# A four-layer graph network: the first 64 tiles of the relation passes read raw input rows, and GpSimd adds the divided sums

**Trace summary.** How to read it: one execution, slowest core, us unless ns; L and a number is a source line. 1 busy time by engine, 2 the same in 40 slices (tenths; PEclk the granted TensorE clock), 3 DMA queues, 4 the chain that set the end, 5 groups by cost and what they waited for, 6 DMA issues and landing times. The chain is left out here.

```text
span 5738.5 us, 103900 instructions
## 1 busy us (share of the span) xinstructions
PE 3026.3 (53%) x15482; PEld 2374.8 (41%) x15483; DVE 2857.6 (50%) x9679; ACT 817.2 (14%) x1685; POOL 3949.1 (69%) x4098
## 2 busy tenths in 40 slices
PE   3666666667333333653333335333333556666667
PEld 2444445444333333433333334333333434445555
DVE  5777777765333333433333335333333546565656
ACT  3222222214000000110000003000000322222220
POOL 3777777721777777657777775777777577777772
PEclk8777777779555655775565657655656655555555
DMA  3222222214222222432222222222222211111111
GB/s 91 54 54 54 53 54 53 54 34 176 56 56 56 56 56 56 154 118 56 56 56 56 56 55 84 56 56 56 56 56 56 52 30 30 30 30 30 30 30 34
DMA packets 283259, 334.74 MB, mean 58 GB/s; under 512 B 163225, under 2 KB 202343, under 8 KB 282663
## 3 DMA queue, kind: packets, MB, share of 16 engines
q0 software_dynamic: 130816, 244.32, 18.1%
q1 hardware_dynamic: 142646, 83.05, 4.7%
q10 hardware_dynamic: 9216, 2.38, 0.2%
HBM read 259.48 MB, written 67.79 MB: 57 GB/s over the span
## 5 line engine op out<-in xcount | busy, mean ns | idle before, releaser
L819 PE MATMUL ps<-s_mat,rows 128*128 128x128 f32 x4992 | 1156.3, 422 | 1777.2 <-DMA rows<-tab_rel,idx_slot 1170.3
L652 POOL DMA_INDIRECT rows<-tab_gat,idx_slot x1664 | 1653.8, 994 | 625.2 <-issue 572.3
L652 POOL DMA_INDIRECT rows<-tab_rel,idx_slot x1616 | 1524.7, 944 | 770.5 <-issue 764.4
L819 PEld LDWEIGHTS ps<-s_mat,rows 128*128 128x128 f32 x4992 | 1063.5, 322 | 1874.2 <-issue 1771.9
L833 DVE TENSOR_TENSOR acc<-acc,ps 128x128 f32 x2496 | 720.0, 288 | 1847.3 <-PE ps L819 1479.3
L652 POOL DMA_INDIRECT rows<-tab_typ,idx_slot x808 | 762.4, 944 | 290.0 <-issue 288.5
L1487 ACT ACTIVATE g_dist<-ps,neg_p 128x512 f32<-128x512 f32 x416 | 285.8, 687 | 1462.8 <-PE ps L1432 1397.5
L826 DVE TENSOR_TENSOR s_mat<-ps,dst_rel 128x512 f32<-128x512 f32 x624 | 423.3, 684 | 40.0 <-ACT acc L948 28.4
L739 PE MATMUL ps<-s_mat,g_weighted 128*128 128x128 f32 x1792 | 439.2, 422 | 0.0
L739 PEld LDWEIGHTS ps<-s_mat,g_weighted 128*128 128x128 f32 x1792 | 376.2, 310 | 94.0 <-issue 94.0
L702 DVE TENSOR_SCALAR s_mat<-iota,dst_rel 128x128 f32<-128x128 f32 x1600 | 364.3, 290 | 0.0
(11 more groups left out here) (201 smaller groups left out, 2972.2 us busy)
## 6 DMA issues: line engine op xcount, KB each, us to landing
rows<-tab_rel ACTq DMA_DIRECT2D x3072, 0.5 KB
rows<-tab_rel SPq DMA_DIRECT2D x3072, 0.5 KB
rows<-tab_gat,idx_slot POOLq DMA_INDIRECT x1664
rows<-tab_rel,idx_slot POOLq DMA_INDIRECT x1616
tab_rel<-p_stage SPq DMA_DIRECT2D x50, 512.0 KB
tab_rel<-s_stage SPq DMA_DIRECT2D x50, 512.0 KB, 3.0
rows<-tab_typ SPq DMA_DIRECT2D x1536, 0.5 KB
rows<-tab_typ ACTq DMA_DIRECT2D x1536, 0.5 KB
```

What stands on the lines that cost most here:

```text
L652: nc.gpsimd.indirect_dma_start(out=rows[:, j, 0:width], out_offset=None, in_=table[:, :], in_offset=bass.IndirectOffsetOnAxis(ap=idx_slot[ ...
L819: last = nc.tensor.matmul(ps[:, j % 2, k * P:(k + 1) * P], rows[:, j * QT + k, 0:D], s_mat[:, j % 2, k, :], start=True, stop=True)
```

**Timings so far.**

- median of 3 runs: 5741.85 us (5741.14 to 5744.06)
- profiled execution: 5740.39 us, span 5738.5 us
- POOL (GpSimd) busy: 3949.1 us, 69%
- PE (TensorE) busy: 3026.3 us, 53%
- DVE (VectorE) busy: 2857.6 us, 50%
- ACT (ScalarE) busy: 817.2 us, 14%
- DMA: 334.74 MB, mean 58 GB/s

**Reference program.**

```python
edge_index = jnp.stack([src, dst])
h = relu(layernorm(x)); x = x + L0_gat(h)          # 4 heads x 32
h = relu(layernorm(x)); x = x + L1_rgcn(h)         # two relation layers, 8 edge kinds:
#   xt = einsum('nd,rde->rne', h, W); msg = xt[rel, src]
#   h = relu(segment_sum(msg, dst) + h @ SW + b)
h = relu(layernorm(x)); x = x + L2_typed(h)        # 2 edge kinds
h = relu(layernorm(x)); x = x + L3_gat(h)          # 4 heads x 16, projected
```

**Change tried.** The first 64 tiles of passes 1 and 2 no longer read rows of the large table. The normalised rows themselves (the layer's input) are stored as `tab_raw`, 128 wide, and GpSimd gathers these 64 tiles from there, once the input is stored, into memory that is unused at that time. The loops of the two passes start at round 1; in each of their 11 rounds six of the raw tiles are worked in between the quads (66 places for 64 tiles, the rest zeros): a one-hot matrix of kind and destination (128 x 1024), two products that sum the raw rows by kind, and eight products by the weight matrices. `dense(1, ...)` is gone; its work is `*_first` in `sum_block`, where denominators are transposed by TensorE in place of the trip through DRAM, GpSimd adds the divided sums to x, and the blocks of the table follow after all bodies are normalised. The second table's input is turned after the last quads, and 8 of its 50 blocks lie between the steps of that round, 42 behind it. The attention bias is added to x in the prologue of pass 0 (`v_keys`), with the keys of the raw tiles. `pick`, whose memory the raw rows borrow, is made again by GpSimd after pass 3.

```diff
+RAW_AT = (0, 2, 5, 7, 10, 12)
+RAW_ROUNDS = ROUNDS - 2
+RAW = RAW_ROUNDS * len(RAW_AT)
...
-            with pool.Fori(0, ROUNDS - 1) as q:
-                gather_round(pool, n, table, width, used, before, q, False)
+            with pool.Fori(0, ROUNDS - 1 - first_round(n)) as q:
+                gather_round(pool, n, table, width, used, before, q + first_round(n), False)
...
                 def pe_rounds(pe, n):
-                    with pe.Fori(0, LAST) as q:
+                    with pe.Fori(0, LAST - first_round(n)) as q:
                         for j in range(SLOT_QUADS):
-                            pe_quad(pe, n, q, j)
+                            pe_quad(pe, n, q + first_round(n), j)
+                            if first_round(n) and j - 3 in RAW_AT:
+                                pe_raw_message(pe, n, q, RAW_AT.index(j - 3))
+                            if first_round(n) and j - 1 in RAW_AT:
+                                pe_raw_sum(pe, n, q, RAW_AT.index(j - 1))
...
+                def dve_raw_hot(dve, n, q, r):
...
+                    nc.vector.tensor_copy(raw_got, region[:, bass.ds(at, 1), :].rearrange("p o c -> p (o c)"))
...
+                    nc.vector.tensor_tensor(raw_hot.rearrange("p (r c) -> p r c", r=R),
+                                            iota_ps.unsqueeze(1).to_broadcast([P, R, P]),
+                                            key.unsqueeze(2).to_broadcast([P, R, P]),
+                                            ALU.is_equal).then_inc(raw["hot"], 1)
+                def pe_raw_sum(pe, n, q, r):
...
+                    for lo in range(0, R * D, 512):
+                        last = nc.tensor.matmul(hot_ps[:, lo:lo + 512], raw_got, raw_hot[:, lo:lo + 512], start=True,
+                                                stop=True)
+                def dve_raw_empty(dve, n, q, r):
...
+                    nc.vector.tensor_copy(raw_sum, hot_ps).then_inc(raw["emptied"], 1)
+                def pe_raw_message(pe, n, q, r):
...
+                    for m in range(R):
+                        last = nc.tensor.matmul(msg_ps, w_rel[n - 1][:, m * D:(m + 1) * D],
+                                                raw_sum[:, m * P:(m + 1) * P], start=m == 0, stop=m == R - 1)
+                def dve_raw_add(dve, n, q, r, j):
...
+                    nc.vector.tensor_tensor(at, at, msg_ps, ALU.add).then_inc(raw["added"], 1)
...
+                def pool_raw(pool, n):
...
+                    if n == 1:
+                        pool.wait_ge(w["back"], nth(1, NBODY))
+                    else:
+                        pool.wait_ge(raw["hot"], RAW)
...
+                    for t in range(SLOTS):
...
+                        nc.gpsimd.indirect_dma_start(
+                            out=region[:, at, :], out_offset=None, in_=tab_raw[n][:, :],
+                            in_offset=bass.IndirectOffsetOnAxis(ap=idx_src[:, t:t + 1], axis=0),
+                        ).then_inc(raw_in, 16)
...
+                def pool_sum1(pool, i):
+                    xs = x_nm[:, i * BODY:i * BODY + blocks_of(i), :].rearrange("p a f -> p (a f)")
+                    pool.wait_ge(one["divided"], i + 1)
+                    nc.gpsimd.tensor_tensor(xs, xs, flat_of(y, i), ALU.add).then_inc(w["added"], 1)
...
+                def dve_first(dve):
+                    for s in range(NBODY + 2):
+                        if s < NBODY:
+                            dve_divide1(dve, s)
+                        if s >= 2:
+                            dve_scale(dve, 1, s - 2)
+                        if 1 <= s < NBODY + 1:
+                            dve_stats(dve, 1, s - 1)
+                    for m in range(NB):
+                        dve_wide(dve, 1, m)
...
+                WIDE_AT = [s for s in range(LAG + 2, LAG + 1 + NBODY) if (s - LAG) % 3]
+
+                def wide_of(s):
+
+                    if s < LAG + 1 + NBODY:
+                        return [WIDE_AT.index(s)] if s in WIDE_AT else []
+                    return range(len(WIDE_AT), NB)
...
-        dense(1, "gat", w_rel[0], R * D, tab_rel1, idx_rel, loop=w_loop[0], loop_bias=bias_loop[0])
```

More of the change, by code:

```diff
@@ L628, in build, with first_round, rounds_before, quads_before @@
         s_ready = sem("s_ready")
+        def first_round(n):
+            return 1 if n in (1, 2) else 0
+        def rounds_before(n):
+            return sum(ROUNDS - first_round(m) for m in range(n)) - first_round(n)
+        def quads_before(n):
+            return rounds_before(n) * SLOT_QUADS
         def feed(sp, index, q, k):
@@ new lines, in pe_raw_message @@
+                def pe_raw_message(pe, n, q, r):
+                    pe.wait_ge(raw["emptied"], nth_raw(n, q, r) + 2)
+                    pe.wait_ge(raw["added"], nth_raw(n, q, r) + 1)
+                    for m in range(R):
+                        last = nc.tensor.matmul(msg_ps, w_rel[n - 1][:, m * D:(m + 1) * D],
+                                                raw_sum[:, m * P:(m + 1) * P], start=m == 0, stop=m == R - 1)
+                    last.then_inc(raw["multiplied"], 1)
+                def dve_raw_add(dve, n, q, r, j):
+                    _, first = nc.values_load_multi_w_load_instructions(
+                        base_row[0:1, bass.ds(q * len(RAW_AT) + r, 1)], engines=(mybir.EngineType.DVE,), min_val=0,
+                        max_val=N, skip_runtime_bounds_check_because="base_row is the minimum of a node's number and N")
+                    dve.wait_ge(raw["multiplied"], nth_raw(n, q, r) + 2)
+                    dve.wait_ge(added, quads_before(n) * QT + 2 * QT + ((q + 1) * SLOT_QUADS + j + 1) * QT)
+                    at = acc[:, bass.ds(first[0], P)]
+                    nc.vector.tensor_tensor(at, at, msg_ps, ALU.add).then_inc(raw["added"], 1)
+                    dve.wait_ge(raw["added"], nth_raw(n, q, r) + 2)
+                    settle(dve)
@@ L876, in pe_wide @@
[L876 to L879, removed]
+                    if n <= 2:
+                        for k, landed in enumerate(wide_stored):
+                            engine.wait_ge(landed, 16 * wide_before(n + 1, k))
+                            settle(engine)
+                        return
+                    for m, landed in enumerate(stored_of[n]):
+                        engine.wait_ge(landed, 16 * len(range(m, NBODY, 2)))
+                        settle(engine)
@@ new lines, in pe_wide @@
+                def pe_wide(pe, n, m):
+                    if n == 1:
+                        pe.wait_ge(w["hidden"], nth(1, m // BODY + 1))
+                    else:
+                        pe.wait_ge(two["finished"], m // BODY + 1)
+                    if n > 1 or m >= 2:
+                        pe.wait_ge(wide["emptied_act"], (n - 1) * NB + m - 1)
+                        pe.wait_ge(wide["emptied_dve"], (n - 1) * NB + m - 1)
+                    for lo in range(0, R * D, 512):
+                        last = nc.tensor.matmul(wide_ps(n, m)[:, lo:lo + 512], acc[:, m * P:(m + 1) * P],
+                                                w_rel[n - 1][:, lo:lo + 512], start=True, stop=True)
+                    last.then_inc(wide["multiplied"], 1)
@@ new lines, in wide_slot_free, with act_wide @@
+                def wide_slot_free(engine, n, m):
+                    before = wide_before(n, m % BODY) + m // BODY
+                    if before:
+                        engine.wait_ge(wide_stored[m % BODY], 16 * before)
+                def act_wide(act, n, m):
+                    act.wait_ge(wide["multiplied"], (n - 1) * NB + m + 1)
+                    wide_slot_free(act, n, m)
+                    nc.scalar.copy(stage[:, m % BODY, 0:512], wide_ps(n, m)[:, 0:512]).then_inc(wide["emptied_act"], 1)
@@ new lines, in sp_raw, with raw_slot_free @@
+                def sp_raw(sp, n, i):
+                    if n == 1:
+                        sp.wait_ge(w["normed"], nth(1, i + 1))
+                    else:
+                        sp.wait_ge(two["copied"], i + 1)
+                    sp.dma_start(raw_of[n][:, i * BODY:i * BODY + blocks_of(i), :],
+                                 hid[:, i % 2, 0:blocks_of(i), :]).then_inc(raw_stored[i % 2], 16)
+                def raw_slot_free(engine, n, i):
+                    before = (n - 1) * len(range(i % 2, NBODY, 2)) + i // 2
+                    if before:
+                        engine.wait_ge(raw_stored[i % 2], 16 * before)
@@ new lines, in act_finish2, with pe_turn2 @@
+                def act_finish2(act, i):
+                    quad_done(act, 1, i + LAG if i + LAG < SLOT_QUADS else SLOT_QUADS - 1)
+                    nc.scalar.activation(acc[:, cols_of(i)], acc[:, cols_of(i)],
+                                         ACT.Relu).then_inc(two["finished"], 1)
+                def pe_turn2(pe, i):
+                    pe.wait_ge(two["finished"], i + 1)
+                    if i == 0:
+                        pe.wait_ge(raw["added"], 1 + RAW)
+                    else:
+                        pe.wait_ge(two["copied"], i)
```

(158 more changed lines are left out.)

266 lines of the change are left out of this document (167 added, 99 removed).

**Predicted.** GpSimd's row gathers were taken to pace the relation passes, and making the next table the time between passes. The terms -154 - 13 + 40 + 10 = -117 gave 5625 us, range 5575 to 5700.

**After the run.** Run time went down by 1.5%.

The kernel with the change takes 5655.25 us (median of 4 runs, 5653.63 to 5656.35) against 5742.11 us for the kernel before (4 runs): ratio 0.9848, interval 0.9831 to 0.9865. That is 87 us less, where 117 us less was forecast. The profiled span is 5654.5 us, 84.0 us under that of before.

What follows compares the result with a forecast made beforehand.

Steps and rivals of the forecast that it cites:

- Two rounds at 77 us each: In the two relation passes: each loses one round of GpSimd gathers, 2 x 77 = 154 us gained.
- The raw tiles hide in the rounds: In relation-pass rounds: six raw tiles add TensorE 25 us (50 at half clock), VectorE 19, so gathers still pace at 77.
- The feared case: In the 22 rounds: the raw VectorE-TensorE chain takes 84 us and more each, +154 us, 5780 us; slower given 0.10.
- The granted clock: TensorE's clock in rounds with raw tiles: it should rise with the load; no size given.
- The first handover: Making the first table, from 1240 us: ends near 1402 against 1415 before, 13 us gained.
- the length of the 13 bodies: In the stage making the first table: thirteen bodies take about 60 us, an estimate.
- The blocks: In the stage making the first table: 50 blocks at 1.95 us follow the bodies.
- the raw gathers fit under the blocks: At the first table: the raw gathers (77 us) fit under 98 us of blocks.
- The second handover: At the second table: 42 blocks after the last quad make 94 us against 55, about 40 us lost.
- The prologue: In the first pass's prologue: new keys and the bias added to x cost VectorE about 10 us.

**Why the prediction was right in direction and 30 us short.**

**The main cause.** The kernel is faster because each of the two relation passes loses a round of gathers: 1007.6 to 930.4 us and 1007.8 to 930.3 us, 154.7 us together. The gathers of raw rows that replace the round run in the handover, the time between the last gather of a pass and the first of the next. With the raw tiles alone undone and the new stages kept, the kernel took 5805.8 us, 1.1% more than the kernel before on the same chip, and both passes were back at 1007.7 us. The two rebuilt handovers take back 65 us of the gain.

**Two rounds at 77 us each: right.** Forecast 154 us, measured 154.7.

**The raw tiles hide in the rounds: right.** With six of them a round stayed at 77 us, while TensorE rose from 30 to 49 us and VectorE from 28 to 44 of the 77. The forecast took 4.2 us of TensorE a tile at full clock, with 0.28 us for a 128-column product. Its row gives 19.5 us for 50 such products, 0.39 us each, as each leaves two instructions. At a granted clock of 0.82 the 512-column products of six tiles took 12.7 us and the 128-column ones 15.6, so 4.7 us a tile, and the slip cost nothing. The feared case, a chain of VectorE and TensorE of 84 us and more per round, didn't come. The granted clock rose from 0.57 to 0.82 of full, as forecast, and the mean 128x128 instruction of the quads, over the whole program, fell from 422 to 381 ns.

**The first handover: wrong, 13 us gained was forecast, 22 us lost was measured.** The step that failed is the length of the 13 bodies (a body is four blocks of 128 node rows): 60 us by estimate, 96.7 us measured. Each engine's work was small, but the in-order queues tied it into a ring. TensorE turns body s, VectorE divides it and only then scales body s-2, ScalarE normalises s-2, TensorE turns that back and only then takes body s+1. That is 7.84 us a body, of which TensorE, the busiest, works 4.1. With VectorE's scale put ahead of its divide, one swap, a body took 4.0 or 4.5 us, the phase 60.2 us, as long as the forecast had it, and the ratio to the kernel before went from 0.9848 to 0.9783, about 37 us. So this order costs more than the whole loss of the handover. The stage also began at 1247.9 us where 1240 was assumed. The blocks went the other way: at a granted clock of 1.00 they follow each other at 1.72 us, over all 50 at 1.77, not at 1.95. In sum the stage ended 36 us later than forecast: 8 by its start, 37 by the bodies, less 9 by the blocks. That the raw gathers fit under the blocks was right: they ran from 1346.8 to 1426.5 us, and pass 1 started at 1437.9.

**The add on GpSimd, not priced in the forecast.** It takes 1.26 us for 128x512 where VectorE took 0.68, and it isn't free though GpSimd has nothing else to do. VectorE's 128x4 scaling step with two tensors from SBUF starts within 0.04 us of it and takes 1.24 us; with the add on VectorE it took 0.16, and a body 6.76 us in place of 7.84. The Trainium skill, "SBUF — State Buffer", section "SBUF: two separate sides", says that GpSimd and VectorE share a port pair as an exclusive lock, whoever starts first, for the whole instruction, where VectorE's operation is in a two-port mode or, against a GpSimd operation that reads SBUF, has two SBUF inputs. By that rule the statistics, which read one tensor, shouldn't suffer, and the traces agree: four of them took 0.86 us beside an add and 0.87 without one. In the end time the 11 us that this freed in the phase can't be told from the spread of the runs. The swap of scale and divide frees the same 1.08 us a body, as it moves the scale away from the add, and that is part of its 37 us.

**The second handover: the size right in part by luck, the reason half right.** About 40 us lost was forecast, 43.0 measured. The forecast put it down to 42 blocks behind the last quad, 94 us in all against 55 before (56.9 measured), and took the raw gathers as hidden. The runs show two branches of nearly equal length, of which the gathers end last. With the raw gathers of this handover left out, it took 94.5 us in place of 99.9, the forecast's 94 by two errors that cancel: the last quad and the turns took 15.7 us, not 8, and the blocks 74 us, not 82. With the blocks also put back between the last quads, it took 63.8. With the blocks early and the gathers kept, it took 141.9 us, as the blocks held up the last quads and so the rows that the gathers wait for. Putting the blocks behind is thus the better of the two orders, and it costs what it costs because 20 us to the first raw gather and 64 x 1.247 = 80 us of gathers follow each other.

**The prologue: the work right, its effect over-priced.** The keys and the bias keep VectorE busy from 110.5 to 120.2 us, the 10 us of the forecast, but the last gather of pass 0 started only 1.0 us later in the trace of the change and up to 6.5 us later in the traces of its variants.

**The handover to pass 4: 5.8 us more, not forecast.** GpSimd makes `pick` again there, in 3.5 and 3.8 us, and then idles 31.75 us, so its own time isn't what counts. But two 128x4 steps of VectorE end within 0.04 us of the ends of GpSimd's two instructions: they take 4.00 and 3.48 us where 0.17 and 0.16 were taken before. The first of the two reads one tensor, so it isn't only operations with two inputs that are held up. VectorE's step from one body to the next takes 11.7 us there, in place of 5.4. With the raw tiles undone `pick` is still made there, the two steps take 3.84 and 3.48 us, and this handover is again 6.6 us longer than before. No run leaves the making of `pick` out, so that it is the whole 5.8 us is read from the traces and not tried.

The sum: -154.7 + 22.3 + 43.0 + 1.0 - 1.4 + 5.8 and 0 for the rest is -84.0 us, the difference of the spans.

**What to carry to other kernels.**

When one engine paces a loop, work moved out of the loop is worth its full issue time, if the others have idle time for what it costs them: here 154.7 us for two rounds of gathers. What must be checked is the handovers, where the moved work needs a place of its own and where all engines wait in turn.

A software pipeline over in-order queues is as fast as its longest ring. Write down, for each engine, what stands ahead of the item that the next engine waits for. Where an old item waits behind a new one (here the scale of body s-2 behind the divide of body s), swap them before adding engines.

When two branches end within 6 us of each other, shortening one gives those 6 us at most, and shortening one at the other's cost gives a loss. Test them as a square of four runs.

**What was not expected of the hardware.**

A 128x4 operation of VectorE that takes 0.16 us took 1.24 us in 10 of 13 bodies, because a GpSimd add of 1.26 us had started 0.04 us before it. Beside GpSimd's making of `pick` two such operations took 4.00 and 3.48 us. And 64 indirect gathers kept their pace of 1.247 us each while 512 KB stores filled the DMA engines to 0.96 of their time (358 GB/s): the stores cost the gathers' issue nothing.
